# Layer 0's row factors: loaded to all partitions by DMA instead of spread by diagonals and fp32 matmuls

## What was changed

The row factors of all tiles are turned once: PE transposes `qcol` (128 x 64) into bank 5, DVE copies it to `tauT` (64 x 128), and SP stores that to a DRAM scratch `tau`. SP then branches as the other engines do and loads, for each tile, 512 consecutive numbers of `tau` to all 128 partitions of one of two buffers `rows` (256 KB written a tile). The load of tile n waits until the weights of tile n - 2 are done. `slot_weights` reads `rows` and no longer a bank. POOL's diagonals and PE's row broadcasts are gone. DVE's stage is written out for the 16 tiles, with the one-hot of n + 1 and not n + 2 ahead of the weights of n.

```diff
-        rows = [at(f"rows_{b}", B + 44 + 4 * b, [P, H, P]) for b in range(2)]
+        rows = [at(f"rows_{b}", B + 44 + 2 * b, [P, H * P]) for b in range(2)]
+        tauT = at("tauT", B + 42.5, [T * H, P])
+        tau = nc.dram_tensor("tau", (T * H, P), F32).ap()
...
+            sp.wait_ge(tau_turned, 1)
+            sp.dma_start(tau[:, :], tauT[:, :]).then_inc(tau_stored, 16)
+            sp.wait_ge(tau_stored, 16)
+
+            def by_slots():
+                for it in range(T):
+                    if it >= 2:
+                        sp.wait_ge(pc_ready, it + 3)
+                    sp.dma_start(rows[it % 2][:, :], tau[H * it:H * it + H, :].rearrange("h p -> (h p)").partition_broadcast(P)
+                                 ).then_inc(rows_loaded[it % 2], 16)
+
+            choose(sp, 0, by_slots, lambda: None)
...
             def by_slots():
-                row_diagonals(0, 0)
-                row_diagonals(1, 1)
-                with pool.Fori(1, HT) as g:
-                    for k in range(2):
-                        row_diagonals(2 * g + k, k)
                 pool.sem_inc(diag_ready, 48)
...
+            pe.wait_ge(exp0_ready, 1)
+            nc.tensor.transpose(bank[5][0:T * H, P:2 * P], qcol[:, :, :].rearrange("p t h -> p (t h)"),
+                                ident[:, :]).then_inc(tau_bank, 1)
+            pe.wait_ge(tau_turned, 1)
             pe.wait_ge(pieces0_ready, 1)
...
                 if not isinstance(it, int) or it < T - 1:
-                    broadcast_rows(it + 1, (b + 1) % 4)
                     gather(it + 1, (b + 1) % 4)
...
+            dve.wait_ge(tau_bank, 1)
+            nc.vector.tensor_copy(tauT[:, :], bank[5][0:T * H, P:2 * P]).then_inc(tau_turned, 1)
             dve.wait_ge(rank_bank, 1)
...
-                dve.wait_ge(rows_bank, it + 3)
+                dve.wait_ge(rows_loaded[it % 2], 16 * (it // 2) + 16)
                 dve.wait_ge(pc_used, it + 1)
                 for c in range(NC):
                     for h in range(H):
                         last = nc.vector.scalar_tensor_tensor(
-                            zc[b][:, c, h, :], bank[4 + 2 * (b % 2)][:, P * h:P * h + P],
+                            zc[b][:, c, h, :], rows[b % 2][:, P * h:P * h + P],
                             wc[b][:, c, H * F1 + h:H * F1 + h + 1], ATc[b % 2][:, c, :], ALU.max, ALU.mult)
...
                 one_hot(0, 0)
-                rounds(dve, next_one_hot, slot_weights)
+                for it in range(T):
+                    if it + 1 < T:
+                        one_hot(it + 1, (it + 1) % 4)
+                    slot_weights(it, it % 4)
```

More of the change, by code:

```diff
@@ L263, in gnn_stack @@
         exp0_ready = sem("exp0_ready")
-        rows_ready = sem("rows_ready")
-        rows_bank = sem("rows_bank")
+        tau_bank = sem("tau_bank")
+        tau_turned = sem("tau_turned")
+        tau_stored = sem("tau_stored")
+        rows_loaded = [sem(f"rows_loaded{b}") for b in range(2)]
         pc_ready = sem("pc_ready")
@@ L333, in gnn_stack @@
         CREDIT = {uv_free: 2, p_free: 2, oT_ready: 4, o_turned: 2, o_kept: 2, at_copied[0]: 2, at_copied[1]: 2, mm_copied: 2,
-                  some_ready: 2, gathered: 2, w_copied: 2, e_copied: 2, rows_bank: 2, pc_ready: 4,
+                  some_ready: 2, gathered: 2, w_copied: 2, e_copied: 2, pc_ready: 4,
                   g3_used: 2, e3_copied: 2, at3_ready: 2, num3_bank: 8, acc_used: 2, t_ready: 4, att3_ready: 8, att3_used: 8, un3_kept: 2,
@@ L500, in over_all @@
                 pool.wait_ge(bc_bank, 48)
[L502 to L509, removed]
-            def by_slots():
-                row_diagonals(0, 0)
-                row_diagonals(1, 1)
-                with pool.Fori(1, HT) as g:
-                    for k in range(2):
-                        row_diagonals(2 * g + k, k)
+            def by_slots():
                 pool.sem_inc(diag_ready, 48)
@@ L660, in over_all @@
             def over_all():
+                act.wait_ge(tau_stored, 16)
                 for n in range(16):
@@ L1048, in by_slots @@
                 pe.wait_ge(pieces0_ready, 25)
-                broadcast_rows(0, 0)
                 gather(0, 0)
@@ L1518, in one_hot @@
                                         .to_broadcast([P, T, P]), ALU.is_equal).then_inc(g_ready, 1)
-            def next_one_hot(it, b):
-                if not isinstance(it, int) or it < T - 1:
-                    one_hot(it + 1, (b + 1) % 4)
             def slot_weights(it, b):
```

## The computation

```python
h = jnp.maximum(_layernorm(x, axis=-1), 0.0)
wh = jnp.matmul(h_mat, weight).reshape(n, H, OUT_PER_HEAD)
logit_parent = jnp.einsum('nhf,hf->nh', wh, a_src)
logit_child = jnp.einsum('nhf,hf->nh', wh, a_dst)
e = jax.nn.leaky_relu(logit_parent[:, None, :] + logit_child[None, :, :], ALPHA)
att = jnp.where(adj[..., None] > 0, e, NEG_BIG)
att = jax.nn.softmax(att, axis=1)
h_prime = jnp.einsum('njh,jhf->nhf', att, wh)
```

## Baseline

| | us |
|---|---|
| median of 3 runs | 708.44 |
| lowest and highest run | 705.57, 711.68 |
| the profiled execution, its own time | 710.04 |
| its span in the trace | 708.1 |
| mean granted TensorE clock, share of full speed | 0.921 |
| busy in the span: PE, DVE, ACT, POOL | 599.1, 506.4, 251.6, 221.3 |

### Its profile

The page is one execution under the profiler, slowest core; times in us unless marked ns, Lnnn a source line. Parts: engine busy times, 40 slices in busy tenths (PEclk is TensorE's granted clock), DMA queues, the critical chain, the costliest instruction groups (busy, mean ns, idle before and its releaser), DMA issues.

```text
span 708.1 us, 15228 instructions
## 1 busy us (share of the span) xinstructions
PE 599.1 (85%) x5771; PEld 548.7 (77%) x5771; DVE 506.4 (72%) x920; ACT 251.6 (36%) x397; POOL 221.3 (31%) x160
## 2 busy tenths in 40 slices
PE   1787799999920999498896599999999999999797
PEld 1676599999920565397883499999999999999797
DVE  3753677777467256446667599999999999999711
ACT  2697011111103124356543133333333333333453
POOL 1128411111002010253532033444444444443441
PEclk9995899999855899699998799999999999999999
DMA  8692000000000000000000000000000000000001
GB/s 312 271 357 106 5 2 2 1 0 0 0 0 0 1 1 0 0 1 1 2 1 1 2 2 1 3 0 0 0 0 0 0 0 0 0 1 1 1 16 45
DMA packets 5970, 20.13 MB, mean 28 GB/s; under 512 B 416, under 2 KB 3360, under 8 KB 3872
## 3 DMA queue, kind: packets, MB, share of 16 engines
q1 hardware_dynamic: 4944, 18.88, 7.0%
q10 hardware_dynamic: 976, 0.59, 0.3%
HBM read 18.42 MB, written 1.05 MB: 27 GB/s over the span
## 4 chain that ended last, share of the span: by engine, by line
PE 27%; DVE 23%; issue 16%; DVEq 1%; ACT 1%; POOL 1%; ACTq 0%; POOLq 0%
PE bank L1087 10%; PE bank L1228 6%; PE bank L1065 6%; DVE denc L1723 5%; DVE tc L1741 4%; DVE yc L1748 4%; DVE h L1340 2%; DVE G L1608 2%; PE bank L1238 2%; PE bank L1117 1%; DVE stats L1294 1%; PE bank L1209 1%; DVE e L1631 1%; POOL rstd L524 1%; DVE mv L1297 0%
## 5 line engine op out<-in xcount | busy, mean ns | idle before, releaser
L1228 PE MATMUL bank<-ATc,denc 128*128 128x128 f32 x1536 | 185.0, 278 | 15.2 <-ACT ATc L854 8.3
L1228 PEld LDWEIGHTS bank<-ATc,denc 128*128 128x128 f32 x1536 | 178.4, 194 | 17.1 <-issue 16.5
L598 POOL TENSOR_TENSOR dTc<-dTc,yc 128x512 f32<-128x512 f32 x64 | 112.6, 1760 | 161.2 <-ACT yc L848 109.5
L1087 PE MATMUL bank<-pcs,Ar 128*128 128x256 f32 x768 | 96.6, 290 | 7.1 <-DVEq L1326 3.7
L1087 PEld LDWEIGHTS bank<-pcs,Ar 128*128 128x128 f32 x768 | 95.4, 198 | 8.8 <-DVEq L1326 4.7
L846 ACT ACTIVATE yc<-bank 128x512 f32<-128x512 f32 x64 | 38.3, 598 | 163.1 <-PE bank L1228 163.1
L1723 DVE TENSOR_SCALAR denc<-cB,rc 128x2048 f32<-128x2048 f32 x48 | 85.1, 1776 | 0.3 <-DVE rc L1715 0.3
L1065 PE MATMUL bank<-pcs,A 128*128 128x385 bf16 x256 | 45.5, 340 | 28.7 <-DVEq L1319 28.7
L1238 PE MATMUL bank<-XW,yc 128*128 128x128 f32 x512 | 67.5, 275 | 1.8 <-DVE yc L1748 1.8
L1748 DVE SCALAR_TENSOR_TENSOR yc<-tc,dTc 128x512 f32<-128x512 f32 x64 | 64.5, 1027 | 0.0
L1238 PEld LDWEIGHTS bank<-XW,yc 128*128 128x128 f32 x512 | 62.1, 192 | 2.1 <-DVE yc L1748 2.1
(11 more groups left out here) (194 smaller groups left out, 780.7 us busy)
## 6 DMA issues: line engine op xcount, KB each, us to landing
a<-in_adj SPq DMA_DIRECT2D x16, 1024.0 KB, 7.3
out<-X SPq DMA_DIRECT2D x4, 256.0 KB, 2.2
W<-in_L_gnn_W ACTq DMA_DIRECT2D x1, 192.0 KB, 6.5
attB<-in_L_gnn_att_weight ACTq DMA_DIRECT2D x1, 128.0 KB, 4.7
a3B<-in_L_gnn_a ACTq DMA_DIRECT2D x1, 128.0 KB, 7.7
W<-in_L_gnn_weight ACTq DMA_DIRECT2D x1, 64.0 KB, 1.9
W<-in_L_gnn_W ACTq DMA_DIRECT2D x1, 64.0 KB, 6.9
X<-in_x SPq DMA_DIRECT2D x1, 0.5 KB, 8.5
```

The source lines that it names most:

```text
L598: nc.gpsimd.tensor_tensor(own, own, yc[b][c][:, :], ALU.mult).then_inc(yd_ready, 1)
L1087: last = nc.tensor.matmul(bank[t % 2][:, 0:2 * D], Ar[t % 4][:, kt, :], pieces[:, kt, :], start=kt == 0, stop=kt == T - 1)
L1228: last = nc.tensor.matmul(bank[c][:, P * k:P * k + P], denc[b][:, part, j0:j0 + P], ATc3[b][:, part, :], start=part == 0, stop=part == NC - 1)
```

## Expected

PE, busy without a gap amid the stage, was taken as the bound. Row broadcasts -12.2, start +2.3 and gap +0.9 sum to -9.0 us: 701.0 for the profiled execution, 699.4 against the 708.44 median, range 696 to 705.

## Timing with the edit

The kernel now needs 1.5% less time.

The changed kernel took 699.26 us in the median of four runs (695.83 to 700.92), the kernel before 707.36 in the four beside them. The ratio is 0.985 with a 95% interval of 0.981 to 0.989: faster by 1.1 to 1.9%. The quotient of these two medians alone is 0.989, at the upper end of it. The profiled execution of the changed kernel took 699.03 us with a span of 697.3, where that of before had 710.04 and 708.1. In a second set the changed kernel took 699.72 (six runs) and the kernel before 710.36, a ratio of 0.984 (0.981 to 0.988).

What follows compares the result with a forecast made beforehand.

Steps and rivals of the forecast that it cites:

- What bounds the stage: Stage from about 74 to 200 us: PE without a gap, 7.33 us a tile, until DVE's 5.4 are reached.
- Row broadcasts off PE: Middle tiles: thirteen broadcasts of 0.94 us leave PE, a tile becomes 6.39 us, -12.2 us.
- the cover: Middle tiles: 2.4 us to spare before PE would wait for one-hot n + 2, now behind the weights.
- POOL's diagonals and weights from SBUF: Within the stage: dropping POOL's 16 products and reading row factors from SBUF each change the time by nothing.
- Start: Start of the stage: gather 2 starts 2.3 us late, 0.6 of it transpose and copy; range 1.3 to 3.3.
- The gap: PE idles 2.9 us between gathers 1 and 2; a possible clock fall counted as +0.9, range 0 to 1.7.
- Loads hidden: Row loads on SP have 9.6 us of cover, the first 6 us to spare, so they cost nothing.
- End: Last slot outputs, where PE falls to half clock: 0, with 1.5 us to either side.
- Part of the slot kept: Rival, middle tiles: PE may wait for one-hot n + 2, 0.5 us a tile stay, 706 us; 12%.
- the slot not the bound: Rival, middle tiles: the tile stays 7.33 us and only the start is paid, 711.6 us; 4%.
- The clock falling amid the tiles: Rival, slot outputs of middle tiles: PE's clock falls, 1.7 us each, 721 us with thirteen falls; 5%.
- DVE as the bound: Rival, middle tiles: weights 1.7 times as long, 5.4 us, tile 7.7 on DVE, 719 us; 4% together with late loads.

Runs made afterwards that it cites:

- experiment 1: Changed kernel with an unread fp32 matmul of the row broadcast's shape put back on PE between slot output and gather of tiles 3 to 15: 710.62 us.
- experiment 4: Changed kernel with the transpose of the row factors and the copy to `tauT` moved earlier, to turned tile 13: 697.24 us (one run).
- experiment 6: Changed kernel with POOL's sixteen diagonals put back, written to a buffer nobody reads: 696.03 us (one run).
- filler: Changed kernel with one unread fp32 matmul of 512 columns on PE ahead of gather 0: 698.56 us (four runs).

## Review

### Why the prediction was right

*What bounds the stage.* PE in the middle tiles, slot by slot: right, and experiment 1 shows it by putting back the slot alone.

*Row broadcasts off PE,* -12.2: measured -12.21, 6.39 us a tile as forecast. One-hot n + 2 behind the weights was never late; the cover held.

*POOL's diagonals and weights from SBUF, nothing:* right for the time, by experiment 1. The twelve weights take 3.24 us from SBUF and took 3.19 from a bank. The saving that the prediction worked out from the Trainium skill (VectorE: DVE Perf Modes, the section on the TRN2 errata), from the 58 and 120 cycles of its table, is not seen here either: 344 ns an instruction in the median, against 341 from the bank before. The prediction left out what that section says below its table: the measured fixed part from SBUF is about 150 cycles and not 58. By that there is no such saving.

*Start,* +2.3: measured +2.18. Inside it terms were off both ways. Transposition and copy cost 0.49 and not 0.6, and the first one-hot comes 0.22 later instead of 0.6, since the time from `dense` to that one-hot was 3.72 and not 3.99 (3.7 to 4.5 in the eleven traces). The clock rises 5.1 us after gather 0's start, nearer to layer 1's 5.64 than to 2.97, and gather 0 takes 6.2 us and not 5.9. The middle of 4.3 was no bad choice all the same: in the eight traces that begin with gather 0 the clock rose 3.9 to 5.7 us after its start, 3.9 in the second trace of the changed kernel.

*The gap,* 2.9 us: measured 2.79. The fall in it, +0.9 as a middle of two ends: this step is off by its whole size, since the clock held in this trace. In seven traces with the gap it held in five (twice in the changed kernel, in experiments 1, 4 and 6) and fell in two, for 1.6 and 2.9 us. So 0 to 1.7 was right as a question and too narrow above; the mean over the seven is 0.6.

*Loads hidden:* right. They land in 3.1 us (the nearest row was a store of 2.2); the first are issued at 72.90, before the estimated 75.3, and no weights wait for one, nor when each is doubled.

*End,* 0 with 1.5 to either side: measured -0.60, all of it in the last slot output but one, 4.19 us and not 4.79, since the clock falls later in it. This is no gain of the change: in the second trace of the changed kernel the part took 14.12 us, 0.03 less than before.

So the stage gave 10.63 us where the sum said 9.0: 0.9 from the fall that did not come, 0.6 at the end, 0.1 at the start. That the median came out within 0.2 us of the forecast is partly luck. The profiled execution took 2 us less than the 701.0 that the steps gave, and it lay at its kernel's median, where that of before lay 1.6 above the median then shown. That median of three runs, 708.44, was low: in the two larger sets it was 710.81 and 710.36, and in the second of these the change gave 10.6 us, as the stage did, and not 9.0.

*The rivals.* Part of the slot kept, and the slot not the bound: refuted by the tile of 6.39. The clock falling amid the tiles: 1.00 in all middle stretches. DVE as the bound: its mechanism is real, as experiment 6 shows, but it came only with POOL at work, makes the weights 1.24 times as long and not 1.7, and leaves DVE 0.25 us a tile short of PE.

### What to carry to other kernels

Where one engine has no gap, an instruction taken off it is worth its start-to-start time in each tile, as long as no other engine takes over as the bound; a dummy of the same shape put back there tests it. Look then at the first tiles of the stage, where another order holds: a step that used to stand ahead may have been what kept the bound engine supplied and its clock up. Here, what was put between two stages cost 0.49 us where the engines hand over to each other, and no cost was seen where loads set the pace, so look for such a place a little earlier.

### What the runs showed of the hardware

- Weights on DVE with operands in SBUF got slower beside POOL's product, twelve in 4.02 us and not 3.24, through one instruction of up to 1133 ns; POOL's product took 1.04 us where it met no one-hot, and up to 3.48 where it lay beside one. Before, the products did the same (1.04 us in thirteen of sixteen, 1.6 to 2.6 in the three beside a one-hot, 1.23 in the mean), but the weights, with one operand in a bank, took 3.19 beside them.
- The same gap of 2.8 us on PE, after gathers 0 and 1, came with a fall of the clock in two traces of seven: once inside the gap, once 0.8 us behind it. One of the two had a filler ahead of gather 0, the other the second loads. What decides it stays open.
- Runs of one kernel differ with the mean granted clock: the changed kernel had spans of 694.1 to 694.4 us at 0.925 in three runs and 697.4 to 700.4 at 0.912 to 0.917 in six, the profiled one 697.3 at 0.924. I didn't follow up where in the program that arises.
